# Scaled cosines from VectorE to ScalarE, and sums of projected parts moved behind the cosines

### Which function is being tuned?

```python
R = jnp.einsum('bnd,ned->bne', attn_r, int_Wr) - jnp.einsum('bnd,ned->bne', attn_i, int_Wi)
I = jnp.einsum('bnd,ned->bne', attn_r, int_Wi) + jnp.einsum('bnd,ned->bne', attn_i, int_Wr)
Ri, Ii = (R[:, :, None, :], I[:, :, None, :])
Rj, Ij = (R[:, None, :, :], I[:, None, :, :])
phase = jnp.arctan2(Ii * Rj - Ri * Ij, Ri * Rj + Ii * Ij)
f = jnp.cos(phase) * strength[..., None]
sup_r = jnp.einsum('bijd,bjd->bd', f, R)
sup_i = jnp.einsum('bijd,bjd->bd', f, I)
...
mr = sup_r @ meas_Mr.T - sup_i @ meas_Mi.T
mi = sup_r @ meas_Mi.T + sup_i @ meas_Mr.T
amp = jnp.sqrt(mr ** 2 + mi ** 2)
out = gelu(layernorm(amp @ post_W.T + post_b))
```

### What was edited?

ScalarE makes the four first terms of a unit's weights (scaled cosine plus the diagonal strength) as before, and then the other eight scaled cosines as well, into the buffer that later holds the products of `super`. VectorE's eight multiply-adds in `cosines` go; two additions of 1024 columns take their place at the head of `super`. A step `sums` is made of the additions of projected parts, which stood in `attn`; from the second quarter on it stands behind `cosines` of the unit before and ahead of its `super`.

```diff
-            steps += [("supT", u - 2), ("cosines", u - 1), ("super", u - 1), ("moments", u - 1)]
+            steps += [("supT", u - 2), ("cosines", u - 1), ("sums", bt), ("super", u - 1), ("moments", u - 1)]
...
-        SUP_PR, SUP_FIRST, SUP_ALL = 9, 11, 21
+        SUP_PR, SUP_FIRST, SUP_COS, SUP_ALL = 9, 11, 13, 15
...
                         act.activation(W[:, j, :], cc[:, pair(i, j), :], ACT.Identity, bias=strength_of(bt, j, j), scale=strength_of(bt, i, j)).then_inc(sem("w_first"), 1)
+
+                    act.wait_ge(sem("sup_v"), SUP_ALL * u + SUP_COS)
+                    for r in range(2):
+                        for j in range(N):
+                            i = OTHERS[j][1 + r]
+                            act.activation(before(u)[5][:, r, j, :], cc[:, pair(i, j), :], ACT.Copy, scale=strength_of(bt, i, j)).then_inc(sem("w_first"), 1)
...
-                if s == "attn":
+                if s == "sums" or (s == "attn" and a == (0,)):
                     (bt,) = a
...
-                    dve.wait_ge(sem("w_first"), 4 * (u + 1))
-                    base = done["sup_v"]
-                    for r in range(2):
-                        for n, j in enumerate((1, 2, 0, 3)):
-                            i = OTHERS[j][1 + r]
-                            if r:
-                                dve.wait_ge(sem("sup_v"), base + n + 1)
-                            mark(dve.scalar_tensor_tensor(W[:, j, :], cc[:, pair(i, j), :], strength_of(bt, i, j), W[:, j, :], ALU.mult, ALU.add), "sup_v")
-                    assert done["sup_v"] == SUP_ALL * (u + 1)
+                    assert done["sup_v"] == SUP_ALL * u + SUP_COS
                 if s == "super":
                     (u,) = a
                     W, prod = before(u)[4:6]
                     RI = RIs[u % 2]
+                    for r in range(2):
+                        dve.wait_ge(sem("w_first"), 12 * u + 8 + 4 * r)
+                        step(dve.tensor_tensor(W, W, prod[:, r], ALU.add), "sup_v")
+                    assert done["sup_v"] == SUP_ALL * (u + 1)
```

More of the change, by code:

```diff
@@ L1344, in _ @@
                     bt, ec = unit_part(u)
-                    Eij, W = before(u)[3:5]
+                    Eij = before(u)[3]
                     pr = pairs(u)
```

### Where does the old version spend its time?

The page is one execution under the profiler, slowest core; times in us unless marked ns, Lnnn a source line. Parts: engine busy times, 40 slices in busy tenths (PEclk is TensorE's granted clock), DMA queues, the critical chain, the costliest instruction groups (busy, mean ns, idle before and its releaser), DMA issues.

```text
span 699.5 us, 10470 instructions
## 1 busy us (share of the span) xinstructions
PE 661.8 (95%) x4408; PEld 559.6 (80%) x4408; DVE 442.4 (63%) x617; ACT 265.3 (38%) x367; POOL 140.3 (20%) x95
## 2 busy tenths in 40 slices
PE   6999999999999989997889999999999999999792
PEld 5678887878887878877788888888888888899760
DVE  4854352553113374577671249996999899699886
ACT  3371120221234555552652242534343362324425
POOL 1522050213225857643502000000000000000000
PEclk9999999999999999999999999999999999999997
DMA  7457236471033059893016462196028304870001
GB/s 272 146 217 249 112 150 260 167 264 61 1 120 108 14 196 221 224 211 116 32 63 271 164 244 74 35 331 235 1 67 294 121 1 173 300 294 1 1 1 60
DMA packets 20991, 102.70 MB, mean 147 GB/s; under 512 B 2496, under 2 KB 2752, under 8 KB 14032
## 3 DMA queue, kind: packets, MB, share of 16 engines
q1 hardware_dynamic: 17472, 89.95, 37.9%
q10 hardware_dynamic: 3472, 12.08, 4.4%
HBM read 79.98 MB, written 22.04 MB: 146 GB/s over the span
## 4 chain that ended last, share of the span: by engine, by line
PE 73%; DVE 14%; ACT 4%; POOL 3%; issue 3%; DMA 2%; SPq 0%; ACTq 0%; DVEq 0%
PE bank L601 45%; PE bank L794 21%; PE bank L732 3%; PE bank L816 2%; POOL sq L1463 2%; POOL sq L1460 1%; DMA ring<-in_wv 1%; DVE R L1139 1%; PE bank L764 1%; DVE R L1361 1%; DMA value_bias<-R 1%; DVE R L1332 1%; DVE R L1368 1%; DVE R_split L1282 1%; PE bank L678 1%
## 5 line engine op out<-in xcount | busy, mean ns | idle before, releaser
L601 PE MATMUL bank<-R_split 128*128 128x512 f32 x1136 | 272.0, 391 | 4.1 <-DVE R_split L1282 1.8
L601 PEld LDWEIGHTS bank<-R_split 128*128 128x128 f32 x1136 | 212.2, 188 | 51.7 <-issue 2.8
L794 PE MATMUL bank<-R 128*128 128x256 f32 x768 | 166.9, 379 | 0.0
L794 PEld LDWEIGHTS bank<-R 128*128 128x128 f32 x768 | 145.6, 190 | 19.4
L601 PE MATMUL bank<-R_split,ring_split 128*128 128x512 f32 x400 | 103.2, 392 | 0.0
L601 PEld LDWEIGHTS bank<-R_split,ring_split 128*128 128x128 f32 x400 | 74.9, 188 | 15.7 <-issue 0.2
L1439 POOL TENSOR_TENSOR R_split<-ring,R_split 128x1024 fp32r<-128x1024 f32 x17 | 43.6, 2586 | 118.8 <-ACT R_split L853 104.1
L1202 DVE COPY R<-bank 128x512 f32<-128x512 f32 x16 | 11.1, 692 | 62.0 <-PE bank L601 59.7
L816 PE MATMUL bank<-R,ring 128*128 128x128 f32 x384 | 45.1, 281 | 0.8 <-ACT R L1040 0.8
L816 PEld LDWEIGHTS bank<-R,ring 128*128 128x128 f32 x384 | 44.8, 198 | 1.0 <-issue 1.0
L1035 ACT ACTIVATE R<-R,stc 128x256 f32<-128x256 f32 x32 | 16.6, 590 | 65.6 <-DVE R L1351 65.6
(11 more groups left out here) (139 smaller groups left out, 739.9 us busy)
## 6 DMA issues: line engine op xcount, KB each, us to landing
R<-weight_sums SPq DMA_DIRECT2D x23, 1024.0 KB, 4.9
R<-in_wint SPq DMA_DIRECT2D x21, 1024.0 KB, 5.3
weight_sums<-R SPq DMA_DIRECT2D x20, 512.0 KB, 3.3
values<-R ACTq DMA_DIRECT2D x16, 512.0 KB, 2.7
R<-values SPq DMA_DIRECT2D x8, 1024.0 KB, 15.9
ring<-in_wv SPq DMA_DIRECT2D x2, 1024.0 KB, 6.9
ring<-in_w2i SPq DMA_DIRECT2D x2, 1024.0 KB, 7.6
ring<-in_wk SPq DMA_DIRECT2D x2, 1024.0 KB, 7.2
```

The lines of the kernel that those rows point to most:

```text
L601: mm = pe.matmul(dst, lhs[x], rhs[y], start=start and n == 0, stop=stop and n == 2)
L794: mm = pe.matmul(bank(key)[:, n * EC:(n + 1) * EC], A[:, q, k, at:at + P], wp_[place][:, n, k, :], start=k == 0 and n == 0, stop=k == KD - ...
```

### What were the times without the change?

| what | before |
|---|---|
| median of 3 runs | 701.96 us (700.93 to 702.35) |
| the profiled execution's own time, span | 701.29 us, 699.5 us |
| TensorE matmul busy | 661.8 us (95%) |
| VectorE busy | 442.4 us (63%) |
| ScalarE busy | 265.3 us (38%) |
| mean granted TensorE clock | 0.986 of full speed |
| VectorE busy between 480 and 530 us | 46.85 of 50 us |
| TensorE busy between 650 and 670 us | 16.5 of 20 us |

### What happened to the run time?

The edit cost 4.6% of the run time.

The changed kernel takes 733.63 us (median of 4 runs, 733.49 to 735.36) against 701.44 us for the kernel before in the same rounds: 32.2 us more, a ratio of 1.046 (95% interval 1.043 to 1.049). The predicted 729 us was 4.6 us short; the range held the time.

What follows compares the result with a forecast made beforehand. The prediction took both TensorE and VectorE to count, VectorE only just ahead. Stalls of 21 us, 4.8 in the last quarter's first unit and 2.1 in the last unit add 28 us: 729 us, range 719 to 738.

Steps and rivals of the forecast that it cites:

- the side: Whole kernel: the change makes it slower, chance 0.94, against 0.04 for faster and 0.02 for within 0.2%.
- The wait for the sums: Last three quarters: sums end 8.7 us later against 1.2 slack; TensorE stalls about 6, 7.5 and 7.5 us, 21 us.
- The sum: Whole kernel: 21 us of TensorE stalls, 4.8 in the last quarter's first unit and 2.1 in the last unit: 28 us.
- the first unit's delay: Each quarter's first unit: evacuation about 2.4 us late behind ScalarE's products and copy, two adds 2.4 more: 4.8 us.
- the stretch from the last quarter's second tile to the last transposes: Kernel's end: 4.8 us from the last quarter's first unit and 2.1 from the last unit's products and add: 6.9 us.
- ScalarE's order: First units: common part's copy stands behind eight more products, ends near 630.0 instead of 625.82; VectorE's evacuation starts 2.4 us late.
- The rival, that slack hides the waits and VectorE's shorter work ends the kernel near 696 us: Whole kernel: unseen slack hides sums and copy; VectorE saves about 0.8 us in each of eight units; chance of faster 0.04.

### Why was the prediction right on the side and the wait, and short by a term?

**Main cause.** In the kernel before, VectorE finished the sums of projected parts 3.0, 1.3 and 1.2 us before TensorE needed them, in the last three quarters. The change cut its busy time by 5.6 us over the kernel (442.4 to 436.8), but made it wait for ScalarE and put these sums, which the third part of an interaction tile needs, behind 4 us of cosine sums. TensorE waits 5.28, 7.10 and 7.10 us for these sums, 19.5 us in all, where it waited for none, and loses 6.2 us to a lower clock behind the waits: 25.7 of 31.7 us by which the two profiled spans differ.

**The wait for the sums.** Forecast: they end 8.7 us late, 4.8 from the first unit of the quarter and 3.9 from their new place, and TensorE waits 21 us over three quarters. Measured: 4.1 us from the first unit and 4.0 from the place, and 19.5 us of waiting. Both halves are real. With the sums back at their old place and the products still on ScalarE the kernel took 723.5 us, and with the sums alone moved 712.8, against 699.4 before. With the sums made on GpSimd it still took 727.6: no wait for sums was left, but TensorE then waited 10.7 us for the superpositions of the earlier units and 10.7 for the last. So the sums are where the delay shows, and VectorE's longer way round a quarter is what it comes from: with the products alone a quarter of VectorE took 69.36 us against 64.11 before. How much of the GpSimd run's time is its own is open, since VectorE's operations ran longer beside GpSimd's adds (2.77 us instead of 0.69).

**The step that failed: the clock was left out.** The sum priced every matmul at its old length. Behind the three waits 64 matmuls took 15.99, 16.83 and 15.57 us, where the same 64 at full clock take 14.05, with a mean granted clock of 0.83 to 0.90 over those stretches: 6.2 us. The clock stood at 0.50 for 3.9, 5.6 and 3.1 us behind the three waits, and each row lost half of that time. This counts in full, since VectorE then waits for each late tile (5.97, 6.32 and 7.75 us for its copy). In the last stretch, after an 8.1 us wait for the last unit's superposition, its transposes, at 0.50 of full clock, took 1.09 us instead of 0.63, and the way from there to the end 1.6 us more. These 7.8 us are more than the whole miss of 4.6 us on the median; two other terms came out too large and hid part of them. The Trainium skill, TensorE: Matmul & The Clock Gate, section What's actually happening, has the clock at either 1.2 or 2.4 GHz and nothing between. The trace agrees: in slices of 0.1 us the third quarter's stretch is at 0.50 of full clock up to 541.6 us and at 1.00 from 541.7 on, and its 0.83 is a mix of the two.

**Terms that were too large.** The forecast took 0.52 us for a product, from the four first terms (2.08 us). The eight other products, which add no bias, take 3.30 us, 0.41 each. So the first unit's delay was 4.1 us instead of 4.8, and the stretch from the last quarter's second tile to the last transposes, forecast at 6.9 us, came to 5.4. With the 19.5 us of waiting for 21, that is 3 us less than forecast, against the 7.8 of the clock.

**ScalarE's order.** That the copy of the common part would queue behind the products, and the adds behind the evacuation, was right: VectorE sits 4.96 us idle for that copy. With the products of a first unit moved behind the copy the kernel took 729.3 us, against 733.6 for the change: the delay of a quarter's first unit fell from 4.1 to 2.4 us. Part of these 2.4 is still ScalarE's order: the square, now behind the products, kept VectorE waiting 2.77 us instead of 1.26.

**The rival, that slack hides the waits and VectorE's shorter work ends the kernel near 696 us**, fell. The work did get shorter, but VectorE's idle time on the copies grew to 39.8 us between 430 and 690 us (4.0 between 430 and 660 us before), half of it (19.8) behind ScalarE's products and half (20.0) where the copy itself waited for a tile of TensorE. The Trainium skill, Perfetto Trace Analysis, section Optimizing Scalar/DVE Operations, says that offloading to ScalarE may make sense if VectorE is saturated. VectorE was 94% busy here (46.85 of 50 us between 480 and 530), and this offload lost 4.6%: the work that left came back as waits.

### What carries over to other kernels?

Price a move of work between engines by the handover: what stands behind it in the receiving engine's order, and what the giving engine then waits for; here 3.3 us of work left VectorE in a unit, 2.5 came back as adds, and in a quarter's first unit VectorE idled 5.0 us for a copy that stood behind the products. Where two engines run just abreast, follow the loop between them once around: in the one run that took away the meeting point of the sums, by giving them to GpSimd, the wait moved to the next one, the superpositions. Add to a forecast stall of TensorE the matmuls behind it at the lower clock, if the next engine waits for them: here 1.5 to 2.8 us each in the changed kernel, and from 0 to 3.05 us behind the waits for the sums in all runs.

### What was not expected of the hardware?

- A stall's price in clock doesn't follow its length. In the changed kernel and its variants, TensorE's 64 matmuls behind a wait for the sums took 14.05 us behind waits of 1.19 and 1.25 us; behind 2.97 us also 14.05, but behind 2.95 us 17.10; behind 5.39 us 16.47 and 16.22; behind 7.10 us 16.83 and 15.57. The price is half of the time that the granted clock stays at 0.50 behind the wait: 6.2 us behind the 2.95 us wait (3.05 lost), 5.6 and 3.1 us behind the two of 7.10 (2.78 and 1.52 lost). Behind a wait of 3.83 us the clock fell only 0.7 us after the matmuls had begun again. What sets the moments of the fall and the rise is not shown.
- GpSimd beside VectorE, in the run with the sums on GpSimd: while a 1024-wide add ran on GpSimd, an add of 512 on VectorE took 2.77 us instead of 0.69, a multiply-add of 1024 2.86 instead of 1.21, and in another quarter a multiplication of 2048 4.32 instead of 2.29.
- Eight scaled copies of 256 columns on ScalarE took 0.41 us each, back to back, and four scaled ones with a bias 0.52.
